# A four-tile projection kernel: 16 instead of 20 chunks visited by the first user tile alone, with new places for the operand preparation and the turning of the means

### Which function is being tuned?

```python
# sequence_ids: 512 users x 200, table: 12500 x 512, proj_w: 512 x 12500, proj_b: 12500
valid = sequence_ids < emb_table.shape[0]
safe_ids = jnp.where(valid, sequence_ids, 0)
seq_emb = emb_table[safe_ids] * valid[..., None]
user_repr = seq_emb.sum(axis=1) / jnp.maximum(valid.sum(axis=1, keepdims=True), 1.0)
logits = user_repr @ proj_w + proj_b        # 512 x 12500, float32
```

### What does the change do?

The table has 16 chunks for tile 0 alone instead of 20; tile 1 then does the last nine of these, tile 1's and tile 2's operations start at the 17th and 36th of the order (21st and 40th before), tile 3's at the 53rd (59th). Loads fall from 46 to 41. A slot's load may start at `free`, the latest of the last uses up to the slot's own. VectorE prepares a chunk after every three rows (two before), the later ones at set rows; those of loads 25 and on come behind all rows. The means are turned one operation ahead of their first use instead of two. Bias broadcasts begin with the 30th entry of the table, so 33 operations take the bias by a matmul (20 before).

```diff
-ALONE = 20
+ALONE = 16
 VISITS = (
     [(c, (0,)) for c in range(ALONE)]
     + [(c, (1,)) for c in range(ALONE - RING, ALONE)]
-    + [(c, (0, 1)) for c in range(ALONE, CHUNKS)]
-    + [(c, (2,)) for c in range(CHUNKS - RING, CHUNKS)]
-    + [(c, (1, 2)) for c in range(5)]
-    + [(c, (3,)) for c in (21, 22, 23, 24, 0, 1, 2, 3, 4)]
-    + [v for n in range(5) for v in ((5 + n, (1, 2, 3)), (ALONE - 4 + n, (3,)))]
-    + [(10, (1, 2, 3))]
-    + [(c, (2, 3)) for c in range(11, 16)]
+    + [(c, (0, 1)) for c in range(16, 20)]
+    + [(c, (0, 1, 2)) for c in range(20, CHUNKS)]
+    + [(c, (2,)) for c in range(16, 20)]
+    + [(c, (3,)) for c in range(16, CHUNKS)]
+    + [(c, (1, 2, 3)) for c in range(7)]
+    + [(c, (2, 3)) for c in range(7, ALONE)]
 )
-HIGH_LAG = 5
-LOW_LAG = 14
-TURN_LEAD = 2
+SPREAD_FROM = VISITS.index((20, (0, 1, 2)))
+TURN_LEAD = 1
+def high_lag(v):
+    if v < 16:
+        return 5
+    if v < CHUNKS:
+        return 4 + (v - 16) // 2
+    return 3 + (v - CHUNKS) // 3 if v < CHUNKS + RING else 3
+def low_row(v):
+    if v < 16:
+        return 16 + 3 * (v - RING)
+    if v < CHUNKS:
+        return min(LATER_ROWS + 14 + 3 * (v - 16), 2 * LATER_ROWS - 1)
+    return (TILES - 1) * LATER_ROWS
...
+    free = [None] * RING + [max(last[:v + 1 - RING]) for v in range(RING, len(loads))]
...
-                    sp.wait_ge(projected, last[v - RING] + 1)
+                    sp.wait_ge(projected, free[v] + 1)
...
-                    if last[v - RING] + HIGH_LAG == n:
+                    if free[v] + high_lag(v) == n:
                         high(v)
...
             for m in range((TILES - 1) * LATER_ROWS):
                 for v in range(RING, len(loads)):
-                    if 2 * last[v - RING] + LOW_LAG == m:
+                    if low_row(v) == m:
                         low(v)
                 add_row(m)
                 q = 1 + m // LATER_ROWS
                 if m % LATER_ROWS == LATER_ROWS - 1:
                     close_mean(q)
                     if q == 1:
+                        user_low(1)
                         sort_later(3)
-                if m % LATER_ROWS == 1 and q > 1:
-                    user_low(q - 1)
+                if m == 2 * LATER_ROWS + SLOTS:
+                    user_low(2)
             user_low(TILES - 1)
```

More of the change, by code:

```diff
@@ L76, in build_program @@
     last = [max(n for n, w in enumerate(work) if w[0] == v) for v in range(len(loads))]
+    free = [None] * RING + [max(last[:v + 1 - RING]) for v in range(RING, len(loads))]
     begin = [min(n for n, w in enumerate(work) if w[1] == q) for q in range(TILES)]
     turn = [None] + [b - TURN_LEAD for b in begin[1:]]
-    spreads = [e for e in range(len(VISITS)) if e >= ALONE]
-    seeds = {n: i for i, n in enumerate(n for n, w in enumerate(work) if w[2] >= ALONE)}
+    spreads = list(range(SPREAD_FROM, len(VISITS)))
+    seeds = {n: i for i, n in enumerate(n for n, w in enumerate(work) if w[2] >= SPREAD_FROM)}
+    first_spread = min(seeds) - BANKS - SPREADS - 2
     seeds_by = {s: max(i for n, i in seeds.items() if work[n][2] == e) + 1 for s, e in enumerate(spreads)}
@@ L224, in _ @@
                 for v in range(RING, len(loads)):
-                    if last[v - RING] == n:
+                    if free[v] == n:
                         load(v)
@@ L409, in _ @@
                 for s in range(len(spreads)):
-                    if s < SPREADS and n == ALONE - BANKS - SPREADS - 2 + s or s >= SPREADS and n + BANKS in seeds and (
+                    if s < SPREADS and n == first_spread + s or s >= SPREADS and n + BANKS in seeds and (
                             seeds[n + BANKS] + 1 == seeds_by[s - SPREADS]):
@@ L642, in _ @@
                     if q == 1:
+                        user_low(1)
                         sort_later(3)
-                if m % LATER_ROWS == 1 and q > 1:
-                    user_low(q - 1)
+                if m == 2 * LATER_ROWS + SLOTS:
+                    user_low(2)
             user_low(TILES - 1)
             for v in range(RING, len(loads)):
-                if 2 * last[v - RING] + LOW_LAG >= (TILES - 1) * LATER_ROWS:
+                if low_row(v) == (TILES - 1) * LATER_ROWS:
                     low(v)
```

### What did one profiled run look like?

The page is one execution under the profiler, slowest core; times in us unless marked ns, Lnnn a source line. Parts: engine busy times, 40 slices in busy tenths (PEclk is TensorE's granted clock), DMA queues, the critical chain, the costliest instruction groups (busy, mean ns, idle before and its releaser), DMA issues.

```text
span 366.4 us, 4631 instructions
## 1 busy us (share of the span) xinstructions
PE 325.0 (89%) x1504; PEld 267.7 (73%) x1504; DVE 229.5 (63%) x403; ACT 196.0 (53%) x248; POOL 147.7 (40%) x144
## 2 busy tenths in 40 slices
PE   0898899997885199999879999889999999999996
PEld 0787788885564188887758888678888888888885
DVE  8989784497997896088975457940058855452000
ACT  1555611335734424556734375854399888775431
POOL 4777777776554437734677773000000000000000
PEclk9999999998999579999989999999999999999999
DMA  7999738999998639997799999476999999952222
GB/s 279 383 389 386 264 97 276 408 402 384 387 388 322 222 119 320 399 398 262 212 395 312 402 397 384 149 229 180 400 402 399 399 398 402 378 185 106 86 111 86
DMA packets 58149, 110.81 MB, mean 302 GB/s; under 512 B 8030, under 2 KB 51728, under 8 KB 58124
## 3 DMA queue, kind: packets, MB, share of 16 engines
q1 hardware_dynamic: 24892, 47.62, 34.9%
q10 hardware_dynamic: 22032, 39.18, 29.1%
q0 software_dynamic: 11200, 23.71, 19.1%
HBM read 97.88 MB, written 25.60 MB: 337 GB/s over the span
## 4 chain that ended last, share of the span: by engine, by line
PE 47%; DMA 30%; DVE 10%; SPq 6%; issue 3%; ACT 3%; DVEq 1%
DMA w_raw<-weight_dram 30%; PE out_ps L329 15%; PE out_ps L331 15%; PE out_ps L336 15%; SPq L212 6%; DVE w_lo L503 4%; DVE acc L563 3%; ACT w_hi L359 3%; PE user_ps L311 1%; DVEq L204 1%; DVE keys L466 1%; DVE mean L569 1%; PE out_ps L324 1%; DVE top L462 1%; DVE late L426 0%
## 5 line engine op out<-in xcount | busy, mean ns | idle before, releaser
L240 POOL DMA_INDIRECT rows<-table_dram,pick x140 | 147.5, 1053 | 77.8 <-DVE acc L563 36.5
L503 DVE TENSOR_TENSOR w_lo<-w_raw,w_hi 128x500 fp32r<-128x500 f32 x184 | 124.5, 678 | 71.7 <-ACT w_hi L359 65.4
L329 PE MATMUL out_ps<-w_hi,user_hi 128*128 128x500 f32 x400 | 158.1, 395 | 3.3 <-ACT out_ps L391 2.8
L331 PE MATMUL out_ps<-w_lo,user_hi 128*128 128x500 f32 x400 | 157.7, 394 | 0.0
L359 ACT ACTIVATE w_hi<-w_raw 128x2000 fp32r<-128x2000 f32 x46 | 86.0, 1870 | 50.3 <-DMA w_raw<-weight_dram 46.9
L336 PE MATMUL out_ps<-w_hi,user_lo 128*128 128x500 f32 x400 | 107.9, 392 | 0.2 <-DVE user_lo L519 0.2
L372 ACT ACTIVATE late<-out_ps 128x500 f32<-128x500 f32 x100 | 58.0, 580 | 86.6 <-PE out_ps L336 79.4
L329 PEld LDWEIGHTS out_ps<-w_hi,user_hi 128*128 128x128 f32 x400 | 76.4, 191 | 20.2 <-issue 4.4
L336 PEld LDWEIGHTS out_ps<-w_hi,user_lo 128*128 128x128 f32 x400 | 76.5, 192 | 16.3 <-DVE user_lo L519 0.6
L331 PEld LDWEIGHTS out_ps<-w_lo,user_hi 128*128 128x128 f32 x400 | 76.5, 191 | 15.4
L563 DVE SCALAR_TENSOR_TENSOR acc<-rows,weight,acc 128x512 f32<-128x512 f32 x99 | 69.9, 750 | 23.6 <-DMA rows<-table_dram,pick 23.6
(11 more groups left out here) (44 smaller groups left out, 43.7 us busy)
## 6 DMA issues: line engine op xcount, KB each, us to landing
w_raw<-weight_dram SPq DMA_DIRECT2D x46, 1000.0 KB, 17.4
logits_dram<-late ACTq DMA_DIRECT2D x100, 250.0 KB, 5.9
late<-bias_dram ACTq DMA_DIRECT2D x53, 250.0 KB, 7.4
rows<-table_dram,pick POOLq DMA_INDIRECT x140, 6.4
late<-ids_dram SPq DMA_DIRECT2D x1, 300.0 KB, 3.2
late<-ids_dram SPq DMA_DIRECT2D x1, 100.0 KB, 2.1
late<-bias_dram SPq DMA_DIRECT2D x2, 48.8 KB
```

Of the source, the lines that this page charges most:

```text
L240: pool.indirect_dma_start(rows[:, n % ROW_RING, :], None, table_dram, bass.IndirectOffsetOnAxis(pick[:, q, k:k + 1].bitcast(U32), 0), boun ...
L329: pe.matmul(out_ps[b], user_hi[:, q, k, :], w_hi[:, j, k, :], start=False, stop=False, skip_group_check=n in seeds)
L331: pe.matmul(out_ps[b], user_hi[:, q, k, :], w_lo[:, j, k, :], start=False, stop=False, skip_group_check=n in seeds)
L503: ins = dve.tensor_tensor(w_lo[:, j, k, :], w_raw[:, j, k, :], w_hi[:, j, k, :].bitcast(F32), ALU.subtract)
```

### How fast was the old version?

| what | value |
|---|---|
| time of the profiled execution / its span | 368.2 us / 366.4 us |
| TensorE matmuls busy | 325.0 us (89%) |
| VectorE busy | 229.5 us (63%) |
| ScalarE busy | 196.0 us (53%) |
| TensorE waiting for a mean (L311 on L569) | 13.6 us in 3 waits, longest 10.2 us |
| TensorE waiting for a chunk's low part (L324 on L503) | 7.4 us in 6 waits, longest 2.4 us |
| chunk loads (w_raw), of 1000 KB | 46, median 17.4 us from issue to landing |
| bias broadcasts, 250 KB each | 53 on the loop's queue |
| mean granted TensorE clock | 0.972 of full speed |

### Did it help?

The edit hardly moved the run time (+0.36%).

| | before | after |
|---|---|---|
| median time | 366.71 us (20 runs) | 368.47 us (20 runs) |
| ratio to before | | 1.0036, 95% interval 1.0022 to 1.0050 |
| profiled execution / its span | 368.2 / 366.4 us | 369.13 / 367.3 us |
| TensorE busy | 325.0 us | 325.2 us |
| VectorE / ScalarE busy | 229.5 / 196.0 us | 215.8 / 180.0 us |

The change is slower by about 0.4%, although VectorE and ScalarE have less to do and 10 MB fewer are moved. The two means tell where the time went. The first is turned 14.8 us earlier with three more operations left (3 x 2.71 = 8.1 us): 6.7 us won. Nineteen operations lie between the two turns in both kernels; they take 181.25 - 112.36 = 68.9 us instead of 186.37 - 127.16 = 59.2: 9.7 us lost. From the second turn to the end 66 operations take 186.0 us where 63 took 180.0: 2.1 us won, once the three operations are taken off.

A forecast was written before the change was run, and what follows sets the result against it. VectorE bounds TensorE from about 80 to 126 us, and TensorE is full from 245 us; second mean at 184 + 1 + 2 (low clock) + 66 x 2.7 + 4 = 369 us, range 361 to 376 us.

The forecast's parts named there:

- First mean: First wait of TensorE for a mean: seven low parts instead of 11, mean near 113 us, 13 us earlier, TensorE gains 5 us.
- The step: VectorE ahead of the first mean, from 78 us: one low part and three rows take about 4.75 us.
- Second mean: Nine chunks prepared between its rows: mean near 184 us against 185.6 before, TensorE waits some 13 us, early gain lost.
- 17 us to land: First of the nine chunks: freed near 121 us, lands some 17 us later, its low part starts near 140 us.
- its 140 and 43 us: Second mean on VectorE: first low part near 140 us, then nine low parts, 22 rows and closing, at least 43 us.
- The end: After the second mean: 66 operations of 2.7 us remain instead of 63, 8 us more, a few us of stalls saved.
- 2 us for the clock: Behind the second mean: 2 us added to the forecast time for the low clock.
- The sum: From the second mean to the end: 184 + 1 + 2 (low clock) + 66 x 2.7 + 4 = 369 us.
- The other side: Lighter DMA lands the nine chunks some 7 us sooner, second mean near 177 us, time 362 us; faster had chance 0.36.

### Why was the prediction right?

The forecast of a small loss held (369 us; 368.47 measured), and its mechanism too: a gain at the first mean, given back at the second.

**Main cause.** The changed kernel wins 6.7 us at the first mean and loses 9.7 us up to the second (68.9 us between the two turns instead of 59.2), where TensorE waits 11.1 us for that mean, against 2.3 us before; an operation at the lower clock follows (5.15 us, against 4.37 us before). Nine chunks (five before) are prepared between the rows of that mean. The first seven kept VectorE at work almost without a pause (19.5 of the 20 us from 140 to 160 us); the last two then stood ahead of the mean's last row in VectorE's fixed order, with 4.6 us of waiting and 5.6 us of work, though TensorE needs them only 8 and 11 operations after the turn. With their low parts alone moved behind the mean, the kernel took 365.60 us, since ScalarE still split the late chunk ahead of the users' high part. With both halves of these two chunks moved behind the turn, and the users' low part moved up, the wait fell to 1.9 us and the time to 357.34 us. With tile 2 begun eight operations later instead, the mean was as late, nobody waited for it, and the kernel took 359.53 us. Both are well under the 366.7 us of before.

**First mean.** Forecast: 13 us earlier, near 113 us, a gain of 5 us and 6 us of idling. The trace: 14.8 us earlier, a gain of 6.7 us, a wait of 4.4 us. The step was right: seven low parts with three rows between them came at 4.71 us a period (from 78.37 to 106.61 us in six periods), forecast 4.75.

**Second mean.** Forecast: first low part near 140 us, at least 43 us to the mean, mean near 184 us, 13 us of waiting. Measured: 135.09 us, 46.1 us to the end of the closing addition, mean at 180.5 us, 11.1 us of waiting. Two terms were off in opposite ways. The first chunk did not take 17 us to land: its load was issued at 120.4 us, and ScalarE took it at 133.2 us as soon as its own place in the order came, with no wait for DMA. And the stretch was longer, because the high parts of the last two chunks came late by 1.5 and 3.2 us, together 4.6 us. The forecast had put only 1 us for such waits on top of its 140 and 43 us; the low parts, rows and closing alone took 41.5 us (46.1 less 4.6). It spoke of low parts some 5 us apart because of the loads; the first seven started 4.7 to 4.9 us apart with hardly a wait, and only the last two were held up by loads.

**The end.** 66 operations instead of 63 behind the second turn, and 2 us for the clock (2.4 measured), were right. The sum gave 369 us as if it were the time, but it counted a span, which the time exceeds by 1.8 us here. It had the second turn at 185 us, 3.8 us too late, and 184.2 us from there to the end, 1.9 us too short; the three errors nearly cancel. The mechanism was right; that the point came within 1 us was luck.

**The other side.** The forecast's strongest way to a faster kernel was that lighter DMA traffic would land the nine chunks 7 us sooner. That came true in part for the first chunk, whose low part started 5 us sooner than forecast, and not for the last: DMA ran at 389 GB/s from 140 to 160 us, and the last load of the nine was ready for ScalarE only at 173.9 us. How far traffic matters was seen when the bias was broadcast earlier: with 13 broadcasts of 250 KB more, the last of the nine loads was ready at 178.6 us, the mean came 4.7 us later and the kernel took 372.05 us, although TensorE had 17 matmuls fewer. The Trainium skill, "DMA: Bandwidth & Descriptors", "Issuing engines are not separate DMA queues", says that transfers started by different engines run on the same 16 DMA engines and interleave; this run agrees, as more broadcasts issued by ScalarE went with a load issued by SyncE that was ready 4.7 us later (178.6 instead of 173.9 us).

**The parts.** Turning the means one operation ahead, alone in the kernel before, gave 362.78 us, 4.0 us less. So the change holds a gain, and the rest of it (the table, the places of preparation and the later bias broadcasts) gave back 5.7 us, more than that. What the three rows between low parts are worth by themselves was not measured.

### What carries over to other kernels?

An engine that works in program order turns each place in that order into a promise: whatever stands ahead of a gating result delays it by its work and by its own waits (here by 5.6 and 4.6 us). Put a task no earlier than its user needs it, on every engine that touches it: moving the low parts alone brought 3 us, since ScalarE still sat on the same late load, and moving both halves, with the users' low part moved up, brought 11. And compare the operations that are ready ahead of a gate with the time until the gate opens; eight more there brought 9 us, nearly as much as an earlier result.

### What did the runs show of the hardware that was not expected?

An issue of a load is not always short. Of the nine loads between the first and the second mean five took 0.37 us each to issue on SyncE, but the last four, of loads 21 to 24, took 3.5, 4.6, 5.7 and 3.6 us, one right behind the other. So load 24's issue began only at 149.03 us, although its slot was free from 143.8 us on. SyncE's timeline (start and length of the issues; the third line is loads 23 and 24 together):

```profile
135.12 3.53 SPq L231 DMA_DIRECT2D w_raw<-weight_dram  x1
...
138.69 4.57 SPq L231 DMA_DIRECT2D w_raw<-weight_dram  x1
...
143.31 9.37 SPq L231 DMA_DIRECT2D w_raw<-weight_dram  x2
...
149.03 3.64 SPq L231 DMA_DIRECT2D w_raw<-weight_dram  x1
```

Loads 22 to 24, whose issues reach beyond 140 us (count, KB, median us from the start of the issue to landing; over the whole kernel it is 17.1):

```profile
w_raw<-weight_dram SPq DMA_DIRECT2D x3, 1000.0 KB, 24.6
```

So part of the last chunk's lateness, the 5.2 us before its issue began, arose on the issuing queue. What held the issues was not tested.

Waits of 2.3 us (second mean, kernel before) and 3.2 us (high part of tile 2, with the two low parts moved) were followed by matmuls 0.41 us apart, at the lower clock; after waits of 1.9 us (second mean, with both halves moved) and 2.6 us (third mean, with tile 2 begun later) the granted clock of the stretch stayed 1.00. The cost of a wait of such a length is not fixed.
